# The cross-attention context read in two layouts through seven buffers, and the dispatch product as two row tiles

### Which function is being tuned?

```python
x = x + _L0_xattn_ref(_layernorm(x, axis=-1), ctx_1024, mask_BxS2_bk0, ...)
x = x + _L0_attn_ref(_layernorm(x, axis=-1), ...)
x = x + _L0_ffn_ref(_layernorm(x, axis=-1), ...)

# in _L0_xattn_ref
scores = jnp.einsum('bqd,bkd->bqk', q, k)
scores = jnp.where(key_mask[:, None, :], -jnp.inf, scores)
attn = jax.nn.softmax(scores, axis=-1)
out = jnp.einsum('bqk,bkd->bqd', attn, v)

# in _L0_ffn_ref
dispatch = jax.nn.softmax(logits, axis=1)
combine = jax.nn.softmax(logits.reshape(B, N, E * S), axis=-1).reshape(B, N, E, S)
slot_in = jnp.einsum('bnd,bnes->besd', xn, dispatch)
h = jax.nn.gelu(jnp.einsum('besd,edh->besh', slot_in, w1) + b1[None, :, None, :], approximate=False)
slot_out = jnp.einsum('besh,ehd->besd', h, w2) + b2[None, :, None, :]
out = jnp.einsum('besd,bnes->bnd', slot_out, combine)
```

### Which lines change?

The context is given in DRAM a second time in d-major order (ctxT), so the 256 context transposes and their 64 copies out of PSUM go, and each tile needs two loads of 2 MB, an item ("T", t) for the scores and an item ("N", t) for the weighted sum. Seven buffers take the 16 items in turn: the three old ones, two halves of the weight room WR, and the rooms of xn and M1. The fold of M2 is moved ahead of the query products in the queries stage, with its halves made by ScalarE, GpSimd and VectorE in a new order. The projection weights, which go to WR, are loaded behind the last context item; in the projections stage ScalarE waits for them later, and makes the high half of Wk behind its tile loop. The score, probability, output and turning banks of the context stage are doubled. The dispatch product becomes two row tiles of 64 rows and 256 columns each, without the zeros, into banks by sequence. The experts' first bias has a semaphore of its own and is loaded in the routing stage.

```diff
...
+NSLOT = 7
+
+CTX_ORDER = (("T", 0), ("T", 1), ("N", 0), ("T", 2), ("N", 1), ("T", 3), ("N", 2), ("T", 4), ("N", 3),
+             ("T", 5), ("N", 4), ("T", 6), ("N", 5), ("T", 7), ("N", 6), ("N", 7))
+
+CTX_SLOT = {item: k % NSLOT for k, item in enumerate(CTX_ORDER)} | {("N", 7): CTX_ORDER.index(("T", 6)) % NSLOT}
+
+def ctx_loads(item):
+
+    k = CTX_ORDER.index(item)
+    return sum(CTX_SLOT[i] == CTX_SLOT[item] for i in CTX_ORDER[:k + 1])
+
+def ctx_before(item):
+
+    k = CTX_ORDER.index(item)
+    return [i for i in CTX_ORDER[:k] if CTX_SLOT[i] == CTX_SLOT[item]][-1]
+
 def products(pe, dst, lhs, rhs, first=False, last=False, chunk_ready=None):
 
...
             with a01:
                 sb01 = buffers(a01)
                 QT = sb01("QT", [P, NC, TOK])
-                ctx = [sb01(f"ctx{u}", [P, 2, KB, D]) for u in range(3)]
+                ctx = [sb01(f"ctx{u}", [P, 2 * KB, D]) for u in range(3)]
+                xn = sb01("xn", [P, T, D])
+                m1_room = sb01("m1_room", [P, 2 * NC, D])
+                slots = [ctx[0][:, :, :], WR[:, 0:2, :, :].rearrange("p a c n -> p (a c) n"),
+                         WR[:, 2:4, :, :].rearrange("p a c n -> p (a c) n"), ctx[1][:, :, :], ctx[2][:, :, :],
+                         xn[:, :, :], m1_room[:, :, :]]
                 mask = sb01("mask", [P, T, KEYS // 4], U32)
                 s_q = sb01("s_q", [P, T])
-                ctx_loaded = [sem(f"ctx_loaded{u}") for u in range(3)]
+                ctx_loaded = [sem(f"ctx_loaded{u}") for u in range(NSLOT)]
                 mask_loaded = sem("mask_loaded")
 
-                def load_ctx(sp, t):
+                def load_ctx(sp, item):
+                    kind, t = item
+                    u = CTX_SLOT[item]
                     for b in range(2):
-                        sp.dma_start(ctx[t % 3][:, b, :, :],
-                                     a["ctx"][2 * t + b].rearrange("(p k) d -> p k d", k=KB)
-                                     ).then_inc(ctx_loaded[t % 3], 16)
+                        if kind == "T":
+                            src = a["ctxT"][2 * t + b]
+                        else:
+                            src = a["ctx"][2 * t + b].rearrange("(p k) d -> p k d", k=KB)
+                        sp.dma_start(slots[u][:, 4 * b:4 * b + 4, :], src).then_inc(ctx_loaded[u], 16)
 
                 with ExitStack() as st:
...
-    M1_hi, M1_lo = sb("M1_hi", [P, NC, D], F32R), sb("M1_lo", [P, NC, D], F32R)
+
+    M1_hi, M1_lo = over("M1_hi", [P, NC, D], "m1_room", 0), over("M1_lo", [P, NC, D], "m1_room", 1)
     XNT_hi, XNT_lo = sb("XNT_hi", [P, NC, TOK], F32R), over("XNT_lo", [P, NC, TOK], "AT")
-    Wv_hi, Wv_lo = over("xWv_hi", [P, NC, D], "WR", 0), over("xWv_lo", [P, NC, D], "WR", 2)
-    Wfc_hi, Wfc_lo = over("xWfc_hi", [P, NC, D], "WR", 1), over("xWfc_lo", [P, NC, D], "WR", 3)
+    Wfc_hi, Wfc_lo = over("xWfc_hi", [P, NC, D], "ctx1", 0), over("xWfc_lo", [P, NC, D], "ctx2", 0)
+    Wv_hi, Wv_lo = over("xWv_hi", [P, NC, D], "ctx1", 1), over("xWv_lo", [P, NC, D], "ctx2", 1)
     U = sb("U", [P, D])
+    bias_shares = sb("bias_shares", [P, D])
     prod = sb("prod_q", [P, D])
...
-            for t in range(3):
-                load_ctx(sp, t)
+            load_ctx(sp, CTX_ORDER[0])
+
+            sp.wait_ge(fold_done, NC + 2)
+            load_ctx(sp, CTX_ORDER[1])
+
+            sp.wait_ge(wfc_shared, 1)
+            sp.wait_ge(vo_hi_ready, 2 * NC)
+            sp.wait_ge(wfc_lo_ready, NC)
+            sp.wait_ge(wv_lo_ready, NC)
+            load_ctx(sp, CTX_ORDER[2])
+
+            sp.wait_ge(m2_done, NC)
+            load_ctx(sp, CTX_ORDER[3])
+            load_ctx(sp, CTX_ORDER[4])
+
+            sp.wait_ge(xnT_turned, T)
+            sp.wait_ge(sq_ready, T)
+            load_ctx(sp, CTX_ORDER[5])
 
...
+            pe.matmul(bank[4][:, :], part_sum[:, :], prod[:, :], start=True, stop=True).then_inc(u_done, 1)
+            turn(2)
+            turn(3)
+
+            pe.wait_ge(m1_ready, NC)
+            pe.wait_ge(wfc_loaded, 16)
+            shares(bank[0], 2, WfcT).then_inc(wfc_shared, 1)
             pe.wait_ge(u_ready, 1)
             pe.wait_ge(qcol_ready, 1)
+            pe.wait_ge(vo_hi_ready, 2 * NC)
+            fold_values(0)
+            turn(4)
+            turn(5)
+            fold_values(1)
+            turn(6)
+            turn(7)
...
+                        pe.wait_ge(shares_read, 3)
                     if half and m == 2:
-                        pe.wait_ge(shares_read, 3)
-                        pe.matmul(bank[4][:, :], part_sum[:, :], prod[:, :], start=True, stop=True
+                        pe.wait_ge(m2_ready, NC)
+                        pe.matmul(bank[4][:, :], part_sum[:, :], bias_shares[:, :], start=True, stop=True
                                   ).then_inc(bias_done, 1)
                     rows = slice(m * P, (m + 1) * P)
                     products(pe, bank[m][:, :], lambda c: M1_hi[:, c, rows], lambda c: XNT_hi[:, c, there], first=True)
                     products(pe, bank[m][:, :], lambda c: M1_hi[:, c, rows], lambda c: XNT_lo[:, c, there])
                     products(pe, bank[m][:, :], lambda c: M1_lo[:, c, rows], lambda c: XNT_hi[:, c, there], last=True
                              ).then_inc(qt_done, 1)
...
-                products(pe, bank[6 + i % 2][:, :], lambda c: Wv_hi[:, c, rows], lambda c: Wfc_hi[:, c, :], first=True)
-                products(pe, bank[6 + i % 2][:, :], lambda c: Wv_hi[:, c, rows], lambda c: Wfc_lo[:, c, :])
-                products(pe, bank[6 + i % 2][:, :], lambda c: Wv_lo[:, c, rows], lambda c: Wfc_hi[:, c, :], last=True
-                         ).then_inc(m2_done, 1)
 
         @block.scalar
         def _(act):
+            for i in range(NC):
+                act.wait_ge(fold_done, 1 + i)
+                act.activation(M1_hi[:, i, :], m1_banks[i][:, :], ACT.Copy).then_inc(m1_hi_ready, 1)
...
     rsum = sb("rsum", [P, T])
     rrec = sb("rrec", [P, T])
 
-    turn_banks, s_bank, p_bank, o_bank, at_bank = bank[0:4], bank[4], bank[5], bank[6], bank[7]
-
-    turned = sem("ctx_turned")
-    turned_read = [sem("ctx_turned_read_dve"), sem("ctx_turned_read_act")]
...
-    NB = 2 * NC
 
     with nc.Block() as block:
         @block.sync
         def _(sp):
-            for t in range(3, T):
-                sp.wait_ge(pv_done, t - 2)
-                load_ctx(sp, t)
+            load_ctx(sp, CTX_ORDER[6])
+            for item in CTX_ORDER[7:]:
+                kind, t = ctx_before(item)
+                sp.wait_ge(scores_done if kind == "T" else pv_done, t + 1)
+                load_ctx(sp, item)
+            for kind, t in CTX_SLOT:
+
+                if CTX_SLOT[kind, t] in (1, 2):
+                    sp.wait_ge(scores_done if kind == "T" else pv_done, t + 1)
             load_projection_weights(sp)
...
-            def turn_context(t):
-                pe.wait_ge(ctx_loaded[t % 3], 32 * (t // 3 + 1))
-                for i in range(NB):
-                    b, c = i // NC, i % NC
-                    n = (NB * t + i - 4) // 2 + 1
-                    if NB * t + i >= 4:
-                        pe.wait_ge(turned_read[i % 2], n)
-                    for k in range(KB):
-                        last = pe.transpose(turn_banks[i % 4][:, k * P:(k + 1) * P],
-                                            ctx[t % 3][:, b, k, c * P:(c + 1) * P], ident[:, :])
-                    last.then_inc(turned, 1)
+            def loaded(item):
+                pe.wait_ge(ctx_loaded[CTX_SLOT[item]], 32 * ctx_loads(item))
+                return slots[CTX_SLOT[item]]
 
             def scores(t):
-                if t:
-                    pe.wait_ge(sm_ready, t)
-                for e in range(2):
-                    pe.wait_ge(turned_read[e], 4 * (t + 1))
+                ctxT = loaded(("T", t))
+                if t >= 2:
+                    pe.wait_ge(sm_ready, t - 1)
                 for c in range(NC):
                     for b in range(2):
-                        last = pe.matmul(s_bank[64 * b:64 * b + 64, :],
+                        last = pe.matmul(s_banks[t % 2][64 * b:64 * b + 64, :],
                                          QT[:, c, t * P + 64 * b:t * P + 64 * b + 64],
-                                         ctxT[t % 2][:, b, c, :], start=(c == 0), stop=(c == NC - 1))
+                                         ctxT[:, NC * b + c, :], start=(c == 0), stop=(c == NC - 1))
                 last.then_inc(scores_done, 1)
 
             def turn_probs(t):
                 pe.wait_ge(prob_ready, t + 1)
-                if t:
-                    pe.wait_ge(probT_ready, t)
-                transposes(pe, p_bank, prob[t % 2], KB).then_inc(prob_turned, 1)
...
         def _(dve):
             for t in range(T + 1):
                 if t < T:
-                    if t >= 2:
-                        dve.wait_ge(scores_done, t - 1)
-                    for i in range(0, NB, 2):
```

(170 more changed lines are left out.)

78 lines of the change are left out of this document (31 added, 47 removed).

### What did one profiled run look like?

The page is one execution under the profiler, slowest core; times in us unless marked ns, Lnnn a source line. Parts: engine busy times, 40 slices in busy tenths (PEclk is TensorE's granted clock), DMA queues, the critical chain, the costliest instruction groups (busy, mean ns, idle before and its releaser), DMA issues. The chain is left out here.

```text
span 588.3 us, 7494 instructions
## 1 busy us (share of the span) xinstructions
PE 511.3 (87%) x2792; PEld 350.8 (60%) x2792; DVE 310.1 (53%) x555; ACT 215.8 (37%) x419; POOL 182.1 (31%) x160
## 2 busy tenths in 40 slices
PE   7599989999968996999997887679795999399997
PEld 3287755565536785778686566458674545284444
DVE  1882044443438876231323699967766781004555
ACT  0160242343344430221310789452333563124333
POOL 0006042211013759000001333336663330004773
PEclk9899999999989997999999879978898999699999
DMA  7970003455622000180586358320000001900111
GB/s 278 327 306 0 1 1 143 153 229 221 257 67 95 1 0 1 47 275 0 159 242 154 127 152 271 150 74 1 1 0 1 1 0 47 283 28 1 55 37 54
DMA packets 21732, 62.37 MB, mean 106 GB/s; under 512 B 2112, under 2 KB 3648, under 8 KB 19520
## 3 DMA queue, kind: packets, MB, share of 16 engines
q1 hardware_dynamic: 21696, 61.90, 31.9%
HBM read 50.35 MB, written 11.53 MB: 105 GB/s over the span
## 5 line engine op out<-in xcount | busy, mean ns | idle before, releaser
L1674 POOL TENSOR_TENSOR so_lo<-so,so_hi 128x512 fp32r<-128x512 f32 x28 | 35.2, 1288 | 60.0 <-ACT so_hi L1755 60.0
L1768 DVE TENSOR_TENSOR so<-bank,M 128x512 f32<-128x512 f32 x32 | 22.1, 691 | 52.3 <-PE bank L1712 48.8
L1700 PE MATMUL bank<-SI,WR 128*128 128x256 f32 x128 | 29.9, 397 | 10.9 <-ACT Hs L1749 9.9
L1700 PEld LDWEIGHTS bank<-SI,WR 128*128 128x128 f32 x128 | 25.4, 200 | 15.8 <-ACT Hs L1749 10.3
L541 PEld LDWEIGHTS bank<-ident,ctx 128*128 128x128 f32 x256 | 27.8, 141 | 8.1 <-issue 7.0
L1564 PE MATMUL bank<-d_bd,XN 128*128 128x512 f32 x64 | 31.0, 630 | 0.8 <-DVE SI L1620 0.8
L541 PE MATMUL bank<-ident,ctx 128*128 128x128 f32 x256 | 30.1, 275 | 1.6 <-PEq L262 0.9
L600 DVE COPY ctxT<-bank 128x512 f32<-128x512 f32 x32 | 21.9, 688 | 17.5 <-PE bank L541 17.2
L1755 ACT ACTIVATE so_hi<-so 128x512 fp32r<-128x512 f32 x32 | 20.2, 633 | 29.7 <-PE bank L1730 18.3
L552 PE MATMUL bank<-ctxT,QT 128*64 128x512 f32 x128 | 29.2, 598 | 1.1 <-ACT ctxT L635 1.1
L525 POOL TENSOR_SCALAR mask_bias<-mask 128x512 f32<-128x512 uint8 x8 | 11.9, 1489 | 59.1 <-DVE sm L606 45.2
(11 more groups left out here) (252 smaller groups left out, 1209.5 us busy)
## 6 DMA issues: line engine op xcount, KB each, us to landing
ctx<-in_ctx SPq DMA_DIRECT2D x16, 1024.0 KB, 6.9
scr_c2p<-qp SPq DMA_DIRECT2D x8, 576.0 KB, 4.8
scr_p2c<-qp SPq DMA_DIRECT2D x8, 576.0 KB, 4.6
c2p<-scr_c2p SPq DMA_DIRECT2D x8, 512.0 KB, 4.0
p2c<-scr_p2c SPq DMA_DIRECT2D x16, 256.0 KB, 5.1
WR<-in_w SPq DMA_DIRECT2D x1, 4096.0 KB, 15.8
X<-in_x SPq DMA_DIRECT2D x1, 2048.0 KB, 11.3
XN<-in_w SPq DMA_DIRECT2D x1, 2048.0 KB, 17.9
```

The costliest lines, as they stand in the source:

```text
L1674: eng.tensor_tensor(so_lo[n % NSO][:, :], so[n % NSO][:, :], so_hi[n % NSO][:, :].bitcast(F32), ALU.subtract).then_inc(ready, 1)
L1700: last = pe.matmul(bank[e % 4][:, 0:B * SL], W1[:, e, c, :], SI[:, c, e, :, :], start=(c == 0), stop=(c == NC - 1))
L1768: dve.tensor_tensor(so[n % NSO][:, :], bank[g][:, :], b2x[:, g, :], ALU.add).then_inc(so_ready, 1)
```

### What were the times without the change?

| what | value |
|---|---|
| median of 3 runs | 593.81 us (592.65 to 597.16) |
| the profiled execution | 590.16 us, span 588.3 us |
| PE busy | 511.3 us, 87% |
| PEld busy | 350.8 us, 60% |
| DVE busy | 310.1 us, 53% |
| ACT busy | 215.8 us, 37% |
| POOL busy | 182.1 us, 31% |
| DMA | 62.37 MB, 106 GB/s over the span |
| context loads | 16 of 1024 KB, a median of 6.9 us from issue to landing |

### What happened to the run time?

The edit saved 7.1% of the run time.

The changed kernel took 550.83 us (median of 4 runs, 550.05 to 552.60) against 593.23 us before (592.38 to 597.16), a ratio of 0.929 with a 95% interval of 0.924 to 0.934. The two profiled executions took 552.6 us (span 550.8) and 590.16 us (span 588.3); the spans differ by 37.5 us.

| stretch of TensorE's work | before, us | after, us | difference |
|---|---|---|---|
| start to the context stage's first product | 72.14 | 72.11 | 0.0 |
| context stage, to the first product with M2 | 100.12 | 81.85 | -18.3 |
| from there to the first product of the heads | 40.22 | 39.34 | -0.9 |
| from there to routing | 236.00 | 236.36 | +0.4 |
| routing, to the first expert product | 44.31 | 37.13 | -7.2 |

What follows compares the result with a forecast made beforehand. The prediction took TensorE to bound the context stage. Its terms, -29 + 4 + 5 + 2 - 7 - 8 = -33 us, gave 561 us, with a range of 548 to 577.

Steps and rivals of the forecast that it cites:

- Transposes: Context stage: without the 32 transposes (3.71 us) a tile needs about 7.9 us instead of 11.54; eight tiles give back 29 us.
- The loads: Context stage: six of sixteen items lie in buffers at its start, ten remain, 58 to 64 us; 4 us charged for lateness.
- The way to 624 us: Context stage: ten remaining items at only 161 GB/s take 130 us, 67 more than TensorE needs; chance of slower 0.03.
- Queries: Queries stage: the fold of M2 waits for halves made by ScalarE and VectorE, where VectorE was busy; 5 us charged.
- Projections: Projections stage: a charge of 2 us, with no reason given.
- Routing: Routing stage: the dispatch product, 31.0 us, halves with two row tiles side by side, then VectorE's chain bounds; 7 us back.
- The early bias: Experts stage: ScalarE waited 13.2 us for biases, TensorE 9.9 us for ScalarE; first bias early gives 8 us back.

### Why was the prediction right in the sum, and where its terms were off?

The forecast of 561 us, with a range of 548 to 577, held: 550.83 us. It was 10 us too cautious. The traces place 4.5 us of that (37.5 us found, 33 forecast). That the sum came so near is in part luck: the largest gain was 10.7 us too big, and three charges and another gain were some 16 us wrong the other way. The remaining 5 us lie between the profiled executions and the medians, which differ by 42.4 us, and no stretch of the traces shows them.

The main cause of the measured outcome is the context stage without its 256 transposes: a tile of it fell from 11.54 to 9.02 us. With the context part alone undone the kernel took 573.73 us instead of 550.83, so it is 22.9 of the 42.4 us. That run undoes the doubled banks and the moved fold as well; but in the six middle tiles of the kernel before PE never waited, so there the gain is PE's own work that is gone, and the queries stage takes as long as before. The experts' early bias is 12.4 us (563.24 us with its load put back into the experts stage) and the dispatch product 6.7 us (557.57 us with the padded product put back).

- **Transposes, 29 us expected, 18.3 us found.** This step failed in its size. It took the 3.71 us of transposes in a tile as pure cost because there was no gap beside them. They had covered a latency: VectorE needs the end of the weighted sum before it can scale the tile that PE turns next. Without the transposes PE idles 0.9 us in each tile, and a tile takes 9.02 us, not 7.9. The kernel before already showed it in its last two tiles, where no transposes followed and PE waited 0.92 us. With PE's turning moved behind the next scores the gap vanished, a tile took 8.34 us and the kernel 546.50 us. The head of the stage lost the rest: PE waits 3.27 us for the first probabilities, and the second tile's scores then took 6.07 us at a granted clock of half speed.
- **The loads, 4 us charged, none found.** The prediction held that only a lead of six items, loaded ahead of the stage, saves the change, and charged 4 us for items that come late. The six were indeed issued ahead, by 51 us, but so long a lead was not needed: with four buffers the kernel took 550.55 us, and PE waited for no load with four or with seven. What was wrong is the rate. The 359 GB/s taken as the full rate are the mean of a window from 20 to 40 us, of which the kernel before moved 419 GB/s from 26 to 38 us; in the changed context stage 424 GB/s were moved. A tile's 4.2 MB then take 9.9 us against 9.02 us of work, and four items ahead suffice for eight tiles. The HBM Reference of the Trainium skill, under Specifications (TRN2), gives about 425 GB/s for a core that streams alone. The 424 GB/s here agree. The Trainium skill's page DMA: Bandwidth & Descriptors, under Where 436 GB/s comes from, says that about 358 GB/s bind a transfer from HBM to SBUF. On this core, running alone, they did not. The way to 624 us that the prediction feared, loads at 161 GB/s, was no limit of the transfers: in the kernel before their queue had waited 63.7 us for PE to free a buffer.
- **Queries, 5 us charged, none found.** The charge was for a fold of M2 that waits for the halves (the high and low parts) of its weights. The context stage began at 72.11 us, as before (72.14). The fold does wait for halves, but it also moved products into a hole: PE had idled 6.00 us before the first turns of xn, waiting for VectorE's low half of M1, and after the change PE waits no more than 1.5 us at a time from those turns to the end of the stage.
- **Projections, 2 us charged, 0.9 us gained.** The prediction gave no reason for this charge. The weights of that stage now come last, and they still land in time: neither PE nor ScalarE waits for a load in that stage.
- **Routing, 7 us expected, 7.2 us by the traces, 6.7 us by the medians.** The forecast was that the product halves and VectorE's chain then bounds the stage. The size was right, and so was the direction of what comes next: PE waits 5.5 us for VectorE's dispatch weights, 3.0 before. VectorE itself still waits 5.5 us in the stage for ScalarE (7.3 before), so the chain is not VectorE's alone. The page TensorEngine Tiling (Array Packing) of the Trainium skill, under Theoretical Speedup, gives up to twice the speed where the small dimension is 64 or less. Here, with a contraction of 64 rows, a tile's product went from 3.67 to 2.00 us, 1.8 times.
- **The early bias, 8 us expected, 12 us found.** The mechanism was right: ScalarE's wait for the biases had held PE. The cut that the prediction made because the second weights come next was not needed, and the clock was left out: before, after 9.9 us of idleness, PE ran its next 3 us of products at a granted clock of 0.50, where now the stretch runs at 1.00 throughout, and the products took 29.9 us in place of 27.9.

### What carries over to other kernels?

Work that fills an in-order engine without a gap may be covering another engine's latency. Before counting all of its time as a gain, look at which two of the engine's remaining instructions become neighbours, and whether the second waits for another engine's answer to the first; if so, move something independent between them.

How many buffers a stream of loads needs follows from the whole stage: with eight tiles and a rate a little under the demand (9.9 us of loading for 9.02 us of work), four did what seven did. A small load that a whole stage waits for belongs into the stage before, under a semaphore of its own.

### What did the runs show of the hardware?

One core's context loads of 1 MB moved 424 GB/s over 20 us. The 359 GB/s of a 20 us window before were a mean: 12 us of it ran at 419 GB/s.

The granted clock after a short wait was not the same in all runs. PE waited 3.27 us for the first probabilities with seven buffers and 3.28 us with four. With seven the scores that followed took 6.07 us, with a granted clock of 0.50 (1.2 GHz) from 80 to 84 us; with four they took 3.65 us at 1.00 (2.4 GHz):

```profile
...
78.57 0.66 PE L135 MATMUL bank<-ident,prob 128*128 128x128 f32 x4 [3.28 <-ACT prob L712]
79.16 3.65 PE L626 MATMUL bank<-WR,QT 128*64 128x512 f32 x16
...
```

With five buffers, and with the attended tile turned later, they took 6.09 and 6.10 us behind waits of 3.28 and 3.27 us. What made the difference is not settled.
